# A four-stage graph network on eight cores: split waits, an epsilon inside the statistics, row sums as a further column

### Which function is being tuned?

```python
# layer 0: attention hops
Xw = X @ Wv + bv
e = leaky_relu(sj[:, None, :] + si[:, :, None] + ab[0], negative_slope=0.2)   # sj, si = Xw @ aw halves
alpha = A * exp(e)
T = alpha / (sum(alpha, axis=-1, keepdims=True) + 1e-12)
H = sum over k of (Xk @ Wk[k] + bk[k]), with Xk = T @ Xk from k to k+1
out = relu(H)
# layer 1: 8 heads, attn = tanh(A * (Xc @ Xp^T)); out = relu(attn @ Xp)
# layer 2: w = softmax over nodes of sum(scores * A); out = w * v
# layer 3: three graph convolutions
x = relu(A @ (x @ W1) + b1); x = relu(A @ (x @ W2) + b2); out = A @ (x @ W3) + b3
# after each layer
x = (x + out - mean) / sqrt(var + 1e-5)
```

### Which lines change?

Seven things change together.

1. Products whose high and low parts came from two engines are cut in two (`a_xpt`, `b_qkv`, `c_h1` and their `_lo`): the part that needs the high operand waits for that alone.
2. The row sums of `alpha` are no longer matmuls of their own (`a_rsum`). The first hop multiplies `alpha`, unscaled, by 257 columns, the last of which is ones; VectorE scales its result by the reciprocal row sums and adds X W1, which ScalarE copied from PSUM (`a_zed`, `a_xw1`).
3. The epsilon addition (`norm_eps`) goes. The statistics of a row get a third group of three numbers, 0, 0 and D x EPS, written once by GpSimd, so that the aggregated variance holds the epsilon.
4. The bias of the last layer is no longer a matmul. GpSimd adds it, loaded to all rows by a DMA, to x3 (`c_x3b`), and the sum that VectorE makes takes that.
5. For the last lane, two f32 matmuls with the identity add x3 and the bias in PSUM, and the norm reads PSUM; its `c_sum` goes. (`c_sum` is called for lanes 0 to 2 only.)
6. Of the 10 + 6 + 6 warming matmul calls, 10 + 6 now stand before the first product and 6 after its first chunk; none stands before `a_y2` of lane 0.
7. The hand-written order of all queues is changed. Weights 7, 6, 4, 5 are split in that order, `start` of ScalarE (a first exponential) moves from the head to behind the attention stage, and the order of lanes changes in many places.

```diff
+        stats = sb("stats", [P, LANES, 4, G, 9])
...
+            def high_rows(dst, hi, b, at, width, start):
+                for c in range(C):
+                    w_high, w_low = weights(at, width, c)
+                    pe.matmul(dst, hi[:, c, b, :], w_low, start=start and c == 0, stop=False, skip_group_check=True)
+                    pe.matmul(dst, hi[:, c, b, :], w_high, start=False, stop=False, skip_group_check=True)
+
+            def low_rows(dst, lo, b, at, width):
+                for c in range(C):
+                    mm = pe.matmul(dst, lo[:, c, b, :], weights(at, width, c)[0], start=False, stop=(c == C - 1),
+                                   skip_group_check=True)
+                return mm
...
-            def a_rsum(t):
-                pe.wait_ge(alpha_ready, t.at(1))
-                for b in range(G):
-                    mm = pe.matmul(t.side[:, 0, D + b:D + b + 1], t.alpha[:, b, :], ones[:, 0:1], start=True, stop=True)
-                mm.then_inc(rsum_mm, 1)
+            def a_ty2(t, b):
+                pe.wait_ge(alpha_ready, t.at(1))
+                if not t.early:
+                    pe.wait_ge(xw1_ready, t.at(1))
+                pe.matmul(t.side[:, b, 0:D + 1], t.alpha[:, b, :], t.y2[:, b, S:Y2W + 1], start=True, stop=True)\
+                  .then_inc(ty2_mm, 1)
...
-            def a_ty2(t):
-                pe.wait_ge(trans_ready, t.at(1))
-                for b in range(G):
-                    mm = pe.matmul(t.half(1, b), t.trans[:, b, :], t.y2[:, b, 0:D],
-                                   start=False, stop=True, skip_group_check=True)
-                mm.then_inc(zed_mm, 1)
...
             def b_qkv(t, b):
                 pe.wait_ge(x2_hi_ready, t.at(1))
+                high_rows(t.bank(b)[:, 0:QKVW], t.x2_hi, b, W_QKV, QKVW, True)
+
+            def b_qkv_lo(t, b):
                 pe.wait_ge(x2_lo_ready, t.at(1))
-                mm = rows_times(t.bank(b)[:, 0:QKVW], t.x2_hi, t.x2_lo, b, W_QKV, QKVW, True, True)
+                mm = low_rows(t.bank(b)[:, 0:QKVW], t.x2_lo, b, W_QKV, QKVW)
...
             def c_s3(t, b):
-                pe.matmul(t.half(b, 0), ones_r[:], bias_rows[:, D:2 * D], start=True, stop=False,
-                          skip_group_check=True)
-                high_rows(t.half(b, 1), t.h2_hi, b, W_S3, False)
+                high_rows(t.half(b, 1), t.h2_hi, b, W_S3, D, True)
...
+            def c_x3b(t, b):        # TensorE, called for lane 3 only
+                pe.wait_ge(x3b_ready, t.at(G, b + 1))
+                pe.matmul(t.half(b, 0), ident[:], t.yb[:, b, :], start=False, stop=False, skip_group_check=True)
...
             def norm_stats(n, t, graphs=range(G)):
                 y = (t.ya, t.ya, t.yb, t.yo)[n]
-                dve.wait_ge(y_ready[n], norm_step(n, t, graphs))
+                if n == 3 and t.last:
+                    y = t.ps
+                    dve.wait_ge(o_mm, t.at(G, graphs[-1] + 1))
+                else:
+                    dve.wait_ge(y_ready[n], norm_step(n, t, graphs))
                 for b in graphs:
-                    op = dve.bn_stats(t.st[n][:, b, :], y[:, b, :])
+                    op = dve.bn_stats(t.st[:, n, b, 0:6], y[:, b, 0:D])
...
-            def norm_eps(n, t, graphs=range(G)):
-                dve.tensor_scalar(t.ve[n][:, part], t.mv[n][:, part, 1], EPS, None, ALU.add).then_inc(ve_ready[n], 1)
...
+            def a_zed(t):
+                dve.wait_ge(rrec_ready, t.at(1))
+                dve.wait_ge(xw1_ready, t.at(1))
+                for b in range(G):
+                    op = dve.scalar_tensor_tensor(t.zed[:, b, :], t.side[:, b, 0:D], t.rrec[:, b:b + 1],
+                                                  t.zed[:, b, :], ALU.mult, ALU.add)
...
             def c_sum(t, b):
-                dve.wait_ge(x_ready[2], t.at(1))
+                dve.wait_ge(x3b_ready, t.at(G, b + 1))
                 dve.wait_ge(o_mm, t.at(G, b + 1))
-                dve.tensor_tensor(t.yo[:, b, :], t.bank(b)[:, 0:D], t.x3[:, b, :], ALU.add).then_inc(y_ready[3], 1)
+                dve.tensor_tensor(t.yo[:, b, :], t.bank(b)[:, 0:D], t.yb[:, b, :], ALU.add).then_inc(y_ready[3], 1)
...
+            def c_x3b(t, b):        # GpSimd
+                pool.wait_ge(b3_loaded, 16)
+                pool.wait_ge(x_ready[2], t.at(1))
+                pool.tensor_tensor(t.yb[:, b, :], t.x3[:, b, :], b3_rows[:], ALU.add).then_inc(x3b_ready, 1)
+
+            def eps_parts():
+                pool.memset(stats[:, :, :, :, 6:8], 0.0).then_inc(eps_ready, 1)
+                pool.memset(stats[:, :, :, :, 8:9], D * EPS).then_inc(eps_ready, 1)
```

More of the change, by code:

```diff
@@ L42 @@
 W_Z = 0
-W_Y2, Y2W = W_Z + C * D, D + 2
+S = 2
+W_Y2, Y2W = W_Z + C * D, S + D
 W_H = W_Y2 + C * Y2W
@@ L73, with __init__ @@
 class Lane:
-    def __init__(self, n, ps, sb):
+    def __init__(self, n, ps, st, sb):
         self.n, self.ps = n, ps[:, n * BANKS:(n + 1) * BANKS, :]
         self.early = n < LANES // 2
+        self.last = n == LANES - 1
         side = n + LANES // 2 if self.early else n
@@ L138, in __init__ @@
         self.rrec = sb(f"rrec{n}", [P, G])
-        self.st = [sb(f"st{i}_{n}", [P, G, 6]) for i in range(4)]
+        self.st = st[:, n]
         self.mv = [sb(f"mv{i}_{n}", [P, G, 2]) for i in range(4)]
-        self.ve = [sb(f"ve{i}_{n}", [P, G]) for i in range(4)]
         self.rs = [sb(f"rs{i}_{n}", [P, G]) for i in range(4)]
@@ L193, in build @@
         ps = ctx.enter_context(nc.psum_tensor("ps", [P, 8, 512], F32))
-        lanes = [Lane(n, ps, sb) for n in range(LANES)]
+        stats = sb("stats", [P, LANES, 4, G, 9])
+        lanes = [Lane(n, ps, stats, sb) for n in range(LANES)]
         l0, l1, l2, l3 = lanes
@@ L284, in build @@
         mv_ready = [sem(f"ln{n}_mv_ready") for n in range(4)]
-        ve_ready = [sem(f"ln{n}_ve_ready") for n in range(4)]
+        eps_ready = sem("eps_ready")
         rs_ready = [sem(f"ln{n}_rs_ready") for n in range(4)]
@@ L318, in load_weights, with load_bias, load_b3, load_c @@
                 sp.dma_start(w_raw[:, a:b], wraw[:, a - C * 2:b - C * 2]).then_inc(w_loaded[n], 16)
+            def load_bias():
+                sp.wait_ge(bias_zeroed, 1)
+                for p0 in (0, DH):
+                    sp.dma_start(bias_raw[p0:p0 + 3, :], bk[:, 0:D]).then_inc(bias_loaded, 16)
+            def load_b3():
+                sp.dma_start(b3_rows[:], bk[0:1, D:2 * D].broadcast_to([P, D])).then_inc(b3_loaded, 16)
+            def load_c():
+                sp.wait_ge(c_zeroed, 1)
+                for q in range(QH):
+                    r = DH * q
+                    sp.dma_start(c_t[r:r + DH, :, r:r + DH], cT[q]).then_inc(c_loaded, 16)
             for c in range(C):
@@ L328, in _ @@
             load_xt(l2)
-            sp.wait_ge(bias_zeroed, 1)
-            for p0 in (0, DH):
-                sp.dma_start(bias_raw[p0:p0 + 3, :], bk).then_inc(bias_loaded, 16)
+            load_bias()
             load_adj(l1)
@@ L339, in _ @@
             load_adj(l3)
[L340 to L343, removed]
+            load_c()
             load_x(l2)
             load_x(l3)
[L346 to L349, removed]
+            load_b3()
+            load_weights(4)
+            load_weights(5)
+            load_weights(6)
+            load_weights(7)
+            store(l0)
+            store(l1)
+            store(l2)
+            store(l3)
             sp.wait_ge(stored, 16 * LANES * G)
@@ L389, in through_adj, with turned_high, turned_low @@
                 mm.then_inc(done, 1)
-            def turned_times(t, bank, at, hi, lo, done):
+            def turned_high(t, bank, at, hi):
                 for m in range(C):
                     for c in range(C):
-                        mm = product(t.half(bank, m), weight_block(at, c, m), (hi[:, c], lo[:, c]),
-                                     m == 0 and c == 0, c == C - 1)
+                        w_high, w_low = weight_block(at, c, m)
+                        pe.matmul(t.half(bank, m), w_low, hi[:, c], start=(m == 0 and c == 0), stop=False,
+                                  skip_group_check=True)
+                        pe.matmul(t.half(bank, m), w_high, hi[:, c], start=False, stop=False, skip_group_check=True)
+            def turned_low(t, bank, at, lo, done):
+                for m in range(C):
+                    for c in range(C):
+                        mm = pe.matmul(t.half(bank, m), weight_block(at, c, m)[0], lo[:, c], start=False,
+                                       stop=(c == C - 1), skip_group_check=True)
                 mm.then_inc(done, 1)
@@ L428, in a_xw1 @@
                     pe.wait_ge(y2_ready, t.at(1))
-                rows_times(t.half(1, b), t.xa_hi, t.xa_lo, b, W_Z, D, b == 0, False, chunks)
+                mm = rows_times(t.half(1, b), t.xa_hi, t.xa_lo, b, W_Z, D, b == 0, False, chunks)
+                if chunks[-1] == C - 1:
+                    mm.then_inc(xw1_mm, 1)
             def a_si(t):
@@ L581, in c_h1, with c_h1_lo @@
```

(114 more changed lines are left out.)

328 lines of the change are left out of this document (166 added, 162 removed).

### What does the profiler show before the change?

One profiled execution on the slowest core, in us unless ns is written; L12 is line 12 of the kernel. 1 busy time (PEld: TensorE's weight loads), 2 busy tenths in 40 slices (PEclk: granted clock), 3 DMA queues, 4 the chain that ended last, 5 costly groups with the idle time before them and its releaser, 6 DMA issues.

```text
span 117.4 us, 2488 instructions; the slowest of 8 cores (115.6 to 117.4 us)
## 1 busy us (share of the span) xinstructions
PE 107.3 (91%) x956; PEld 98.3 (84%) x956; DVE 81.8 (70%) x240; ACT 63.0 (54%) x142; POOL 17.9 (15%) x34
## 2 busy tenths in 40 slices
PE   5989999999999999998999987889999999999920
PEld 5989999999998988997778865688999999999700
DVE  0225334767969939964979689998797856349992
ACT  2626036332593845665385694286549586986400
POOL 6000700000210300010130002220202300005360
PEclk9999599999999999999999999999999999999995
DMA  2999999300000000000000000000000000000405
GB/s 64 200 268 317 281 287 224 125 0 0 3 6 0 0 0 6 0 3 6 0 0 0 0 6 0 0 0 8 0 0 0 0 6 0 0 0 0 149 30 179
DMA packets 5462, 6.35 MB, mean 54 GB/s; under 512 B 838, under 2 KB 4166, under 8 KB 5452
## 3 DMA queue, kind: packets, MB, share of 16 engines
q1 hardware_dynamic: 5020, 5.68, 16.4%
q10 hardware_dynamic: 432, 0.53, 2.2%
HBM read 5.16 MB, written 1.05 MB: 53 GB/s over the span
## 4 chain that ended last, share of the span: by engine, by line
PE 72%; DVE 12%; DMA 6%; ACT 3%; POOL 2%; issue 2%; ACTq 1%; POOLq 0%; DVEq 0%
PE ps L357 11%; PE ps L358 10%; PE ps L359 10%; DMA wv_cols<-in_wvT 6%; PE ps L387 6%; PE ps L523 4%; PE ps L458 3%; PE ps L480 3%; PE ps L588 3%; PE ps L593 3%; PE ps L589 3%; DVE st L1095 3%; PE ps L380 3%; POOL rs L1434 2%; PE ps L498 2%; DVE space L1117 2%
## 5 line engine op out<-in xcount | busy, mean ns | idle before, releaser
L1434 POOL TENSOR_TENSOR rs<-ve,neg_half 128x2 f32<-128x2 f32 (+1 forms) x20 | 14.0, 706 | 86.2 <-DVE ve L1110 86.2
L357 PE MATMUL ps<-w_hi,split 128*128 128x256 f32 (+2 forms) x64 | 20.9, 327 | 0.1
L358 PE MATMUL ps<-w_lo,split 128*128 128x256 f32 (+2 forms) x64 | 19.6, 306 | 0.0
L359 PE MATMUL ps<-w_hi,split 128*128 128x256 f32 (+2 forms) x64 | 19.4, 303 | 0.0
L864 ACT ACTIVATE space<-ps 128x512 f32<-128x512 f32 x20 | 11.5, 598 | 4.5 <-PE ps L458 2.0
L1117 DVE TENSOR_SCALAR space<-space,mv,rs 128x256 f32<-128x256 f32 x32 | 11.9, 407 | 2.7 <-POOL rs L1434 2.5
L357 PEld LDWEIGHTS ps<-w_hi,split 128*128 128x128 f32 x64 | 12.8, 200 | 0.5 <-issue 0.5
L358 PEld LDWEIGHTS ps<-w_lo,split 128*128 128x128 f32 x64 | 12.8, 200 | 0.2
L359 PEld LDWEIGHTS ps<-w_hi,split 128*128 128x128 f32 x64 | 12.8, 199 | 0.0
L1095 DVE BATCH_NORM_STATS2 st<-space 128x6 f32<-128x256 f32 x32 | 12.3, 416 | 0.2
L1199 DVE TENSOR_TENSOR space<-ps,space 128x1024 f32<-128x1024 f32 x8 | 9.6, 1220 | 2.2 <-PE ps L523 2.1
(11 more groups left out here) (94 smaller groups left out, 232.6 us busy)
## 6 DMA issues: line engine op xcount, KB each, us to landing
w_raw<-in_wraw SPq DMA_DIRECT2D x5, 256.0 KB, 7.2
space<-in_x SPq DMA_DIRECT2D x4, 256.0 KB, 6.3
out<-space SPq DMA_DIRECT2D x8, 128.0 KB, 1.8
space<-in_xT SPq DMA_DIRECT2D x3, 256.0 KB, 7.5
space<-in_aT SPq DMA_DIRECT2D x4, 128.0 KB, 7.1
w_raw<-in_wraw SPq DMA_DIRECT2D x1, 384.0 KB, 6.8
wv_cols<-in_wvT ACTq DMA_DIRECT2D x1, 262.5 KB, 7.3
w_raw<-in_wraw ACTq DMA_DIRECT2D x2, 128.0 KB, 3.9
```

Source lines behind the costliest of these rows:

```text
L357: pe.matmul(dst, left[1], right[0], start=start, stop=False, skip_group_check=True)
L358: pe.matmul(dst, left[0], right[1], start=False, stop=False, skip_group_check=True)
L359: return pe.matmul(dst, left[0], right[0], start=False, stop=stop, skip_group_check=True)
L1434: pool.tensor_tensor(t.rs[n][:, part], t.ve[n][:, part], neg_half[:, part], ALU.pow)\
```

### What were the times without the change?

| | |
|---|---|
| time, median of 3 | 118.14 us (118.11 to 118.97) |
| the profiled execution: span of its slowest core | 117.4 us (all cores 115.6 to 117.4) |
| mean granted TensorE clock, slowest core / others | 0.971 / 0.989 to 0.997 |
| TensorE busy | 107.3 us, 91% |
| VectorE busy | 81.8 us, 70% |
| ScalarE busy | 63.0 us, 54% |
| GpSimd busy | 17.9 us, 15% |
| chain that ended last, by engine | PE 72%, DVE 12%, DMA 6%, ACT 3%, POOL 2%, issue 2% |

### What was predicted before the run?

TensorE was taken to bound the kernel from about 9 to 111 us. The terms 1.4 + 0.5 + 0.6 + 0.5 gave 3.0 us, of which 2.5 us was kept: predicted 115.6 us, range 113.6 to 117.8.

### Faster or slower?

The kernel now needs 1.1% less time.

The changed kernel takes 117.3 us (median of 20 runs, 116.47 to 119.2), the kernel before 118.34 us (20 runs beside it). The ratio is 0.989, with a 95% interval of 0.9865 to 0.9919: 1.3 us faster, where 2.5 us had been forecast.

What follows compares the result with a forecast made beforehand.

Steps and rivals of the forecast that it cites:

- 1.4 us off TensorE, for row sums in a further column and the bias off TensorE: TensorE's queue: row sums 1.36 us and bias matmuls 0.96 us go, identity products 0.86 us come back; net about 1.4 us.
- 0.5 us at the head: Before the first product with the second weight: half of twelve warming matmuls (1.67 us) now stand earlier, maybe giving 0.5 us.
- 0.6 us where VectorE sets TensorE's pace, 70 to 80 us: VectorE loses epsilon additions (0.12 us each), waits for high parts only; 0.6 of TensorE's idle 1.7 us back.
- 0.5 us behind the last matmul: Last lane's chain behind the last matmul: an addition (0.42 us) and an epsilon (0.12 us) leave, 0.5 us.
- The epsilon's share of this term: Behind the last matmul: one epsilon addition leaving the last lane's chain, 0.12 us.
- The reserve of 0.5 us for small waits of reordered queues: Whole kernel: of the 3.0 us sum only 2.5 us is kept, as reordered queues bring small waits.
- GpSimd's additions as a rival only: Additions delay norms' reciprocal roots, TensorE waits for scaled hops: 4.0 us back, 119.6 us; slower by over 1%: 0.11.

### Why the prediction had the direction right and the size too large

The forecast was 2.5 us less, 115.6 us; the kernel became 1.3 us faster (ratio 0.989, interval 0.9865 to 0.9919), 117.3 us, inside the range. The gain came mainly from TensorE's stretch: from its first product with weight 1 to its last matmul 96.9 to 97.3 us on a core that did not wait for the copy, instead of 98.5 to 98.6, with 1.4 us of work taken out of its queue. How much of the rest each reordering or split wait gave was only argued, not tried. The main cause of its being half of the forecast is two helpers of the change whose cost was not in the sum: GpSimd's additions of the last bias, and the load that fetches this bias to all rows. With the additions left out and the load issued behind the weights, the kernel took 114.55 us, ratio 0.970. Neither alone gave that: with the load last it took 116.45 us (0.987), and with the additions left out 117.90 us (0.999).

- **1.4 us off TensorE, for row sums in a further column and the bias off TensorE.** The prices hold: the 257th column is free (0.87 us a lane beside 0.86), and the identity products cost 0.43 us a graph.
- **0.5 us at the head.** Right on the mean of the cores only: the first product with weight 1 starts at 10.4 to 12.1 us instead of 11.2 to 11.9, by core 1.3 us earlier to 0.4 us later. The forecast had half of the twelve warming matmuls before this product moved; all twelve now stand ahead of everything. The 32 records of warming that now run ahead of everything take 5.3 us on one core and 6.8 us on another, as the distance from one to the next halves earlier or later (timeline of TensorE, start and length in us, first core 5, then core 1); before, 20 of them ran and ended at 5.1 us on core 1, which then waited for the first weight until 5.7 us, so that part of such a difference was hidden. The forecast took one core for all, and the time is that of the slowest of eight.

```profile
1.20 5.25 PE L690 MATMUL ps<-ones 128*128 128x128 f32 x32 [1.20 <-POOL neg_half L1514]
```

```profile
1.20 6.76 PE L690 MATMUL ps<-ones 128*128 128x128 f32 x32 [1.20 <-POOL neg_half L1514]
```

- **0.6 us where VectorE sets TensorE's pace, 70 to 80 us.** There TensorE's idle time fell from 1.7 to 0.1 us, more than the 0.6 that was counted. But from 40 to 70 us it idles 2.1 us, all of it for ScalarE's copies (waits of 0.9, 0.7 and 0.5 us), where it had idled 1.2 us: the order of the queues took back 0.9 us. The whole stretch gained 1.7 us, where 2.0 (the first and this term) had been counted. The epsilon by itself, on the kernel before, was worth 0.5 us of this stretch and nothing that the time shows (ratio 1.0006, 0.9972 to 1.004).
- **0.5 us behind the last matmul.** The number came out, 4.9 to 5.5 us instead of 5.6 to 6.0, but by luck. The chain of the engines became 0.9 us shorter (the last store is issued 2.4 us behind the last matmul instead of 3.3), and that store then took 2.1 to 2.7 us to land instead of 1.9 to 2.3. With the load last, where it took 2.1 to 3.3 us, the stretch was 4.9 to 6.0 us, 0.2 us less than before on the mean. The epsilon's share of this term was nothing by itself: taken out of the kernel before alone, it left the last store's issue at 3.3 us.
- **The reserve of 0.5 us for small waits of reordered queues, and GpSimd's additions as a rival only.** This is the step that failed. Taking the additions away, with the load last in both, moved the ratio from 0.9874 to 0.9702, 1.9 us: 1.0 us of it on the way to the last matmul (95.8 against 96.8 to 96.9 us), and 1.1 us behind it on the mean of the cores (4.5 against 5.6). The rival (additions that delay the reciprocal roots of the norms behind them) had the right engine and the wrong way. On the way to the last matmul no reciprocal root came late, as VectorE's row scalings waited for them the same 0.8 and 0.5 us with and without the additions; VectorE's own operations ran slower beside them, a pair of row scalings 1.05 us instead of 0.74 and one low part 1.12 instead of 0.69. Behind the last matmul the engines did the same in the same time, and the last store landed after 2.8 us instead of 1.8, beside a load of 8 KB of instructions that only the kernels with the additions have there; that this load is the cause is likely and not shown. An operation with an input in PSUM, the weighing of V, kept its 0.48 us. The Trainium skill's page "SBUF — State Buffer", under "Who interferes with whom", says that VectorE and GpSimd share a port pair, that `tensor_scalar` can take it and that an operation with two SBUF inputs contends with GpSimd's reads; by that rule just these two kinds slow down and the one that reads PSUM does not, and the trace agrees.
- **The load of the bias was not in the forecast at all.** The forecast has no term for it: it was put at nothing, without a reason. It is 128 packets of 1 KB that all read one row of memory, on all eight cores: on the slowest core the DMA engines stay busy and move 36 to 89 GB/s for four microseconds, against 156 to 234 with 128 different rows of another tensor in its place. Behind it come weights 4 to 7, and ScalarE's splits of 4 and 7 stand ahead of a copy that TensorE's first hop of lane 2 needs. On four of the eight cores TensorE waited 0.4 to 1.9 us for that copy. With the load behind the weights, or with different rows, no core waited, and the kernel took 116.45 and 116.47 us. That these two times are below 117.3 is within the intervals (0.9874 and 0.9865 against 0.9892); the load's cost in time is shown by the pair without GpSimd's additions, 117.90 us (ratio 0.9987) with the load first and 114.55 us (0.9702) with it last.
- **A wait costs more than its length.** On the core that waited 1.9 us, the way from the first product with weight 1 to the last matmul was 3.7 us longer than on an undisturbed one (100.6 against 96.9): TensorE's granted clock fell to its lower level of 1.2 GHz behind the wait (0.50 from 30.3 to 32.0 us), and four pieces of a hop took 1.61 and 1.71 us instead of 0.87. On the core that waited 1.2 us it was 1.3 us longer. The Trainium skill's page "TensorE: Matmul & The Clock Gate", in its Part 1, names the two levels and idling as what leads to the lower; the trace agrees as to both.

Open: why the load, with GpSimd's additions away, cost over 3 us and, as it stood in the change, only about 0.8 us. The waits in the profiled executions differ (six cores and up to 2.5 us, against four and 1.9), as does the landing of the load (8.2 to 9.5 us against 7.7 to 8.7), and the chips may; the two kernels were not run side by side. With the load first, leaving the additions out even made the ratio worse (0.9987 against 0.9892), so the two costs do not add up in every pair of runs. It was not tried whether the landing of the last store follows the load of instructions, or whether the bias load is slow for its one row or for where the tensor lies. Nor was it tried what the additions would cost on another engine, or where else in GpSimd's queue they could stand.

### What carries over to other kernels?

Price every helper that a change brings along: the DMA that fetches an operand once, and the operation that is moved to an "idle" engine. A row wanted in all partitions is cheap in bytes, but here a load that read it 128 times held the queue; issue it last, or try to make the copies on the chip (not tried here). An addition on GpSimd was paid for by VectorE's operations on SBUF beside it, so count 0.3 to 0.4 us of VectorE for one of this size, or place it where VectorE reads PSUM. Do not stop at the last matmul: compare there when the last store is issued and when it lands, and what else the DMA queues carry between the two. Where a time is that of the slowest of eight cores, ask of each wait for a load what it does to the unluckiest core.

### What did the runs show of the hardware?

- A DMA of 128 packets of 1 KB from one row, issued on eight cores at about the same time, landed after 7.7 to 8.7 us; from 128 rows of another tensor, at the same place in the queue, after 4.4 to 5.9 us. On one core the packets of 1 KB that started from 17 to 20 us took 175 to 435 ns on the mean of a microsecond, against 45 to 87.
- A `tensor_scalar` of 128x256 f32 from SBUF to SBUF on VectorE takes 410 ns, and 723 ns on average when an addition of 128x256 runs on GpSimd at the same time (six cases on one core).
- The last store, 128 KB, landed after 1.7 to 2.1 us in two kernels (16 cores), and after 2.1 to 3.4 us in four (32 cores) whose engines did the same at the same times before it; in these a load of 8 KB of instructions started among its packets and took 0.3 to 1.8 us.
- The aggregation of statistics takes a third triple of numbers, 0, 0 and D x EPS, at 177 ns instead of 167 ns, and so adds the epsilon for 10 ns where an operation took 120 to 170 ns.
